# Four chained attention layers: first layer's scores as float32r stacks, masks added in VectorE's maximum, three layers' outputs laid dense by DMA, new step order

**Trace summary.** How to read it: one execution, slowest core, us unless ns; L and a number is a source line. 1 busy time by engine, 2 the same in 40 slices (tenths; PEclk the granted TensorE clock), 3 DMA queues, 4 the chain that set the end, 5 groups by cost and what they waited for, 6 DMA issues and landing times.

```text
span 2738.8 us, 59469 instructions
## 1 busy us (share of the span) xinstructions
PE 2564.0 (94%) x23424; PEld 1944.6 (71%) x23424; DVE 1839.7 (67%) x3835; ACT 1349.9 (49%) x2001; POOL 942.9 (34%) x1158
## 2 busy tenths in 40 slices
PE   7999999989999999988888888989999899999998
PEld 4777777667777778766665665666676668888877
DVE  4666666586666665677767777888878885555552
ACT  0333333344444444444445565666666565555543
POOL 0011111144444443344434565566443342222220
PEclk7999999999999999999999999999999999999999
DMA  3220100122111111122222222222322221111110
GB/s 93 73 74 26 33 26 22 51 72 69 57 57 61 63 57 42 66 86 75 74 82 84 89 76 73 70 74 72 128 87 86 78 84 65 65 67 66 61 61 13
DMA packets 125932, 181.67 MB, mean 66 GB/s; under 512 B 39657, under 2 KB 45977, under 8 KB 125466
## 3 DMA queue, kind: packets, MB, share of 16 engines
q1 hardware_dynamic: 105178, 174.97, 18.5%
q0 software_dynamic: 20480, 2.91, 0.8%
HBM read 40.12 MB, written 4.19 MB: 16 GB/s over the span
## 4 chain that ended last, share of the span: by engine, by line
PE 80%; DVE 9%; ACT 6%; issue 3%; SPq 1%; DMA 1%; POOL 0%; ACTq 0%; DVEq 0%
PE ps_pv L759 11%; PE ps_nat L567 10%; PE ps_st L588 8%; PE ps_misc L855 8%; PE ps_misc L681 5%; PE ps_misc L791 4%; ACT pt L922 4%; PE ps_misc L718 3%; PE ps_misc L824 3%; PE ps_nat L571 3%; PE ps_misc L770 2%; PE ps_misc L826 2%; PE ps_misc L825 2%; DVE mx L1139 2%; PE ps_st L592 2%
## 5 line engine op out<-in xcount | busy, mean ns | idle before, releaser
L922 ACT ACTIVATE pt<-ps_st 128x1024 f32<-128x1024 f32 (+1 forms) x768 | 758.5, 988 | 633.6 <-PE ps_st L592 277.7
L1139 DVE TENSOR_REDUCE mx<-ps_nat 128x4 f32<-128x1024 f32 x640 | 781.8, 1222 | 411.9 <-PE ps_nat L567 283.7
L1260 POOL DMA_DIRECT2D q_st<-shifts_t x640 | 378.9, 598 | 676.4 <-DVE shifts_t L1154 675.6
L588 PE MATMUL ps_st<-q_st,k_st 64*128 64x256 f32 (+1 forms) x2560 | 325.3, 332 | 91.6 <-ACT pt L922 90.2
L759 PE MATMUL ps_pv<-pt,vaug 128*32 128x256 f32 (+1 forms) x6144 | 374.5, 386 | 0.0
L588 PEld LDWEIGHTS ps_st<-q_st,k_st 64*128 64x128 f32 x2560 | 195.2, 187 | 245.6 <-issue 171.3
L1292 POOL TENSOR_TENSOR xn<-xn,tiles 128x512 f32<-128x512 f32 x128 | 163.8, 1280 | 556.7 <-DVE xn L993 313.7
L567 PE MATMUL ps_nat<-k_st,q_st 64*128 64x256 f32 (+1 forms) x2560 | 270.9, 287 | 24.3 <-DVE mx L1139 15.2
L759 PEld LDWEIGHTS ps_pv<-pt,vaug 128*32 128x32 f32 x6144 | 183.9, 113 | 130.2 <-issue 22.1
L1284 POOL TENSOR_TENSOR rstd<-var,half_pow 128x2 f32<-128x2 f32 x144 | 101.6, 709 | 464.4 <-DVE var L989 463.4
L855 PE MATMUL ps_misc<-weights,hT 128*128 128x256 f32 x1024 | 235.5, 381 | 0.0
(11 more groups left out here) (141 smaller groups left out, 4609.2 us busy)
## 6 DMA issues: line engine op xcount, KB each, us to landing
k_st<-qk SPq DMA_DIRECT2D x480, 128.0 KB, 2.1
q_st<-qk SPq DMA_DIRECT2D x480, 128.0 KB
q_st<-shifts_t POOLq DMA_DIRECT2D x640, 4.0 KB, 1.7
weights<-in_weights SPq DMA_DIRECT2D x19, 512.0 KB, 4.6
cT<-in_ctx_t SPq DMA_DIRECT2D x32, 256.0 KB, 2.8
cn<-in_ctx SPq DMA_DIRECT2D x32, 256.0 KB, 2.8
xT<-in_x_t SPq DMA_DIRECT2D x16, 256.0 KB, 4.1
xn<-in_x SPq DMA_DIRECT2D x16, 256.0 KB, 2.7
```

Of the source, the lines that this page charges most:

```text
L588: return nc.tensor.matmul(ps_st[:, j, kh, 0:S - q0], lhs, rhs, start=kh == first, stop=last)
L922: nc.scalar.activation(pt[:, g % PT_SLOTS, :, 0:used], ps_st[:].rearrange("p j a b -> p j (a b)")[:, :, 0:used], ACT.Exp, scale=SCALE).the ...
L1139: last = nc.vector.reduce_max(out, ps_nat[:], AX)
L1260: nc.gpsimd.dma_start(rows[:, b], shifts_t[32 * b:32 * b + 32, i, :]).then_inc(split_in[rot][i], 16)
```

**Old kernel.**

| measure | before |
|---|---|
| median of 3 runs | 2727.22 us (2725.37 to 2733.98) |
| profiled execution, its span | 2738.8 us |
| TensorE (PE) matmuls busy | 2564.0 us, 94% |
| VectorE (DVE) busy | 1839.7 us, 67% |
| ScalarE (ACT) busy | 1349.9 us, 49% |
| GpSimd (POOL) busy | 942.9 us, 34% |
| chain that ended last | PE 80%, DVE 9%, ACT 6%, issue 3%, SPq 1%, DMA 1% |

**Computes.**

```python
def _L0_xattn_ref(q, k, v, attn_mask, pad_mask, ...):            # A0
    qp = (q @ Wq.T + bq).reshape(-1, H, seq, HD)                 # heads are slices of the flat rows, not of the features
    ...
    scores = jnp.einsum('bhqd,bhkd->bhqk', qp, kp)
    scores = jnp.where(pad_mask == 0, -jnp.inf, scores)
    scores = jnp.where(attn_mask == 0, -jnp.inf, scores)
    attn = jax.nn.softmax(scores / sqrt(HD), axis=-1)
    out = jnp.einsum('bhqk,bhkd->bhqd', attn, vp).reshape(-1, seq, D)
    y = x + (out @ Wo.T + bo)
    ...                                                          # layer norm
x = _L0_xattn_ref(x, ctx_1024, ctx_1024, ...)   # A0
x = _L1_xattn_ref(x, ctx_1024, ctx_1024, ...)   # A1, then a feed-forward of 1024 with tanh
x = _L2_xattn_ref(x, ctx_1024, ...)             # A2 (causal, on x itself), A3 (on the context), feed-forward of 256
x = _L3_xattn_ref(x, ctx_1024, ctx_1024, ...)   # A4 (on x itself), A5 (on the context), feed-forward of 1024
```

**Patch.**

- A0's q and k are now split into a high (ScalarE copy, float32r) and a low part (GpSimd subtraction) and laid by DMA into the same 64-row stacks as the others, so its scores are float32r matmuls as well; its padding penalty is a stack row.
- In A0 and A2 the "nat" masks are no longer added by matmuls. VectorE instead runs, for each pair, four tensor_tensor_reduce instructions (add the mask, take the maximum), one for each head and half of the queries: over 256 keys in A0, over 128 or 256 in A2. The masks of the "st" orientation stay matmuls.
- In A1, A4 and A5 the transposes "otr" and "ott" and their copies are gone. The values are laid so that numerator and denominator columns alternate, DMAs ("odm") pick the numerators from ote into ot and the denominators into den, VectorE inverts den, it goes to a buffer in DRAM ("rst") and comes back spread over the partitions into on ("rld"), and VectorE multiplies ot by on ("oml"). The output projection's weights are reordered on the host.
- All steps have new time stamps (one of the six lists of each kind is shown, A0 before the scores and A4 after them), and the splitting of weights (WSP) too.

```diff
-PEN, SHIFT = HD, HD + 1
...
+HI_SLOT = 2
...
+DENSE = (1, 4, 5)
+NUM, DEN = slice(0, 2 * HD, 2), 1
...
-    0: [("ldt", 0, -15.8), ("pq", 0, -9.85), ("pk", 0, -6.7), ("pen", 0, -6.05), ("pk", 1, -5.5),
-        ("pq", 1, -3.6), ("pvv", 0, 0.2), ("pvt", 0, 5.9), ("pvt", 1, 6.55)],
...
+    0: [("ldt", 0, -13.44), ("pq", 1, -13.42), ("pk", 1, -11.77), ("pq", 0, -11.46), ("pk", 0, -10.24),
+        ("qhi", 0, -8.46), ("qlo", 0, -7.19), ("khi", 0, -5.48), ("pen", 0, -5.28), ("klo", 0, -4.59),
+        ("qin", 0, -4.38), ("kin", 0, -3.51), ("qin", 1, -2.4), ("pen", 1, -1.24), ("kin", 1, 0.17),
+        ("pvv", 0, 0.31), ("pvt", 0, 6.01), ("pvt", 1, 6.46)],
...
-    4: [("otr", 0, 15.6), ("otr", 1, 17.95), ("ott", 0, 18.5), ("opr", 0, 20.8), ("lnA", 0, 24.9),
-        ("lnB", 0, 37.8)],
...
+    4: [("odm", 0, 13.13), ("odm", 1, 13.67), ("rcp", 0, 18.12), ("rst", 0, 19.22), ("rld", 0, 19.74),
+        ("oml", 0, 21.51), ("opr", 0, 22.78), ("lnA", 0, 25.48), ("lnB", 0, 40.24)],
...
-WSP = {1: (10, 4, 2), 2: (-38, 3, 8), 4: (-32, 3, 8), 5: (-32, 4, 8)}
+WSP = {1: (11, 4, 3), 2: (-37, 3, 8), 4: (-35, 3, 8), 5: (-21, 4, 11)}
...
-        q, k = qk0[:, 0], qk0[:, 1]
+        raw = [[qk0[:, c, r] for c in range(2)] for r in range(2)]
...
-                        if n >= B + 2:
+                        c = "qin kin".split().index(kind)
+                        if n >= 2:
                             sp.wait_ge(st_done, nth(("st", n - 2, 4 * i + 3)))
-                        elif n == B and i == 0:
+                        else:
                             sp.wait_ge(rows_in, 64)
-                        hi, lo = (part[i:P:2, rot, 0 if kind == "qin" else 1] for part in (upper, lower))
-                        if kind == "qin":
-                            wait_out(sp, ("pq", n, 0))
-                            dst, parts, done = q_st[:, rot, 4 * i:4 * i + 4].bitcast(F32), (hi, hi, lo), q_in[rot][i]
-                            if n == B and i == 0:
-                                sp.wait_ge(zeros_made, 2)
+                        dst, done = (q_st, k_st)[c][:, rot, 4 * i:4 * i + 4].bitcast(F32), (q_in, k_in)[c][rot][i]
+                        if c == 0:
+                            sp.wait_ge(zeros_made, 2)
                             sp.dma_start(dst[HI_R:P:LO_R - HI_R], zeros[:].unsqueeze(1).to_broadcast([4, 4, S])).then_inc(done, 16)
-                        else:
-                            wait_out(sp, ("pk", n, 0))
-                            dst, parts, done = k_st[:, rot, 4 * i:4 * i + 4].bitcast(F32), (hi, lo, hi), k_in[rot][i]
-                        for part, src in enumerate(parts):
+                        if a == 0:
+                            sp.wait_ge(high_made[c], n + 1)
+                            sp.wait_ge(low_made[c], n + 1)
+                            hi, lo = (part[GROUP * i:GROUP * i + GROUP:2] for part in (high[c].bitcast(F32), raw[1 - rot][c]))
+                        else:
+                            wait_out(sp, ("pq pk".split()[c], n, 0))
+                            hi, lo = (part[i:P:2, rot, c] for part in (upper, lower))
+                        for part, src in ((0, hi), (1 + c, hi), (2 - c, lo)):
                             sp.dma_start(dst[part:P:STEP], src).then_inc(done, 16)
...
-                        sp.dma_start(k[PEN:P:SLOT, n % ROT],
-                                     pen_row[u:u + 1, :].unsqueeze(1).to_broadcast([1, H, S])).then_inc(pad_in[rot], 16)
+                        sp.dma_start(k_st[PEN_R:P:GROUP, rot, 4 * i:4 * i + 4].bitcast(F32),
+                                     pen_row[u:u + 1, :].unsqueeze(1).to_broadcast([1, 8, S])).then_inc(pen_in[rot][i], 16)
...
+                    elif kind == "odm":
...
+                        sp.wait_ge(ote_ready, nth(("pvout", n, i)))
...
+                        if a == 5 and u > 0:
+                            sp.wait_ge(xF_split, nth(("xfl", n - 1, 0), lambda m, j: attention(m) == 5))
+                        sp.dma_start(ot[GROUP * i:GROUP * i + GROUP], ote[0:P:2, i]).then_inc(o_in[i], 16)
+                        sp.dma_start(den[GROUP * i:GROUP * i + GROUP, :], ote[DEN:P:SLOT, i]).then_inc(den_in, 16)
+                    elif kind == "rst":
+
+                        sp.wait_ge(den_inverted, nth(("rcp", n, 0)))
+                        sp.dma_start(t["kept"][rot], den[:]).then_inc(den_kept, 16)
+                    elif kind == "rld":
+
+                        sp.wait_ge(den_kept, 16 * nth(("rst", n, 0)))
+                        spread = t["kept"][rot].unsqueeze(1).to_broadcast([2 * QUADS, HD, 2 * S])
+                        sp.dma_start(on[:].rearrange("p c s -> p (c s)"), spread).then_inc(den_spread, 16)
                     elif kind == "store":
...
                 def nat_part(e, j, hf):
 
                     _, n, p = e
-                    g, c = 2 * (p % 2) + j, p // 2
                     keys = (hf + 1) * P if attention(n) == 2 else S
-                    if attention(n) == 0:
-                        lhs = q[SLOT * g:SLOT * g + PEN + 1, n % ROT, c, hf * P:(hf + 1) * P]
-                        rhs = k[SLOT * g:SLOT * g + PEN + 1, n % ROT, c, 0:keys]
-                    else:
-                        lhs = q_st[GROUP * j:GROUP * j + GROUP, n % 2, p, hf * P:(hf + 1) * P]
-                        rhs = k_st[GROUP * j:GROUP * j + GROUP, n % 2, p, 0:keys]
-                    last = hf == 1 and attention(n) not in (0, 2)
-                    return nc.tensor.matmul(ps_nat[:, j, hf, 0:keys], lhs, rhs, start=hf == 0, stop=last)
-
-                def nat_mask(e, j, hf):
-                    if attention(e[1]) == 0:
-                        return nc.tensor.matmul(ps_nat[:, j, hf, :], ident_b[:], mask0[:, hf, :], start=False, stop=hf == 1)
-                    return nc.tensor.matmul(ps_nat[:, j, hf, hf * P:(hf + 1) * P], ident_b[:], causal[:],
-                                            start=False, stop=hf == 1)
+                    lhs = q_st[GROUP * j:GROUP * j + GROUP, n % 2, p, hf * P:(hf + 1) * P]
+                    rhs = k_st[GROUP * j:GROUP * j + GROUP, n % 2, p, 0:keys]
+                    return nc.tensor.matmul(ps_nat[:, j, hf, 0:keys], lhs, rhs, start=hf == 0, stop=hf == 1)
...
 
                 def scores(nat, st):
 
-                    apart = (nat is None or attention(nat[1]) > 0) and (st is None or attention(st[1]) > 0)
                     if st:
                         need_st(st)
-                    if nat and not apart:
-                        need_nat(nat)
-                    for half in range(2):
-                        for j in range(2):
-                            if nat and not apart:
-                                last_nat = nat_part(nat, j, half)
-                        for j in range(2):
-                            if st:
+                        for half in range(2):
+                            for j in range(2):
                                 last_st = st_part(st, j, 1 - half if attention(st[1]) == 2 else half)
-                        if half == 1:
-                            if nat and not apart and attention(nat[1]) not in (0, 2):
-                                last_nat.then_inc(nat_done, 1)
-                            if st and attention(st[1]) not in (0, 2):
-                                last_st.then_inc(st_done, 1)
-                    if nat and apart:
+                        if attention(st[1]) not in (0, 2):
+                            last_st.then_inc(st_done, 1)
+                    if nat:
                         need_nat(nat)
                         for half in range(2):
                             for j in range(2):
                                 last_nat = nat_part(nat, j, half)
-                        if attention(nat[1]) != 2:
-                            last_nat.then_inc(nat_done, 1)
-                    if nat and attention(nat[1]) in (0, 2):
-                        for j in range(2):
-                            for hf in range(2):
-                                last_nat = nat_mask(nat, j, hf)
                         last_nat.then_inc(nat_done, 1)
...
                             for kh in range(2):
                                 q0 = kh * P if a == 2 else 0
                                 for j in range(4):
-                                    s = 8 * i + 4 * c + j
-                                    at_p = (n * PAIRS + s // 2) % PT_SLOTS
+                                    if a == 0:
+                                        p, m = 4 * i + 2 * c + j % 2, j // 2
+                                        s = 4 * (p % 4) + 2 * i + m
+                                    else:
+                                        p, m = 4 * i + 2 * c + j // 2, j % 2
+                                        s = 2 * p + m
+                                    at_p = (n * PAIRS + p) % PT_SLOTS
                                     last = nc.tensor.matmul(ps_pv[32 * j:32 * j + 32, c, q0:S], vaug[:, rot, kh, s, :],
```

(91 more changed lines are left out.)

186 lines of the change are left out of this document (95 added, 91 removed).

**Effect.** The kernel now needs 4.3% less time.

The changed kernel takes 2612.86 us (2611.88 to 2613.53, 4 runs) against 2727.64 us; the ratio is 0.9572 (0.9556 to 0.9587), so it is about 115 us faster. The profiled execution has a span of 2610.1 us against 2738.8.

A forecast was written before the change was run, and what follows sets the result against it. The prediction took TensorE to bound A0, A1 and A5, with A2 and A4 mixing TensorE with score buffer waits. Gains of 75 (A0), 25 (A2), 60 (A1 and A5) and 20 (A4) summed to 180 us: 2547 us, range 2480 to 2630.

The forecast's parts named there:

- TensorE sets the pace in A0, A1 and A5: Whole stages before the change: TensorE busy 481.22 of 492 us in A0, 494.53 of 510 in A1, 491.51 of 504 in A5.
- What leaves TensorE, 271 us: A0, A1, A2, A4, A5: nat masks 80.6 and 51.4 us, output path transposes some 90, A0's scores 49; together 271 us.
- 90 us were said: A1, A4 and A5: half of 120.9 us of ote transposes, with 29.8 us of back transposes, leaves TensorE.
- 49 us: A0's scores: saved if they run at the other float32r scores' busy time, 114 and 132 ns each against 147.
- The dearer maximum: VectorE in A0 and A2: tensor_tensor_reduce priced like a product, 424 ns over 256 elements, 286 over 128; A0 217 us against 156.
- the slower case: VectorE in A0 and A2: tensor_tensor_reduce takes twice the product's time, kernel some 2840 us; slower by over 0.3% given 0.05.
- A0 gains 75: A0: TensorE falls to about 352 us, VectorE rises to about 368; imperfect overlap gives 417 us for 492.
- A2 gains 25: A2: TensorE falls from 369.73 to 318 us, VectorE rises from 277.86 to 319; of 51 us, 25 counted.
- A1 and A5 get 60 in full: A1 and A5: the 60 us of output path transposes leaving TensorE all shorten the kernel.
- steps of slack: Output path of A1, A4 and A5: the new DMAs and the DRAM round trip have slack, so no cost was counted.
- A4 gains 20: A4, mixing TensorE work with waits for single score buffers: 20 of 30 us of removed transposes shorten the kernel.

**Why the prediction's direction and range were right and its size was not.**

The kernel got 115 us faster, as an additive split of the runs shows: A0's float32r stacks with the new step order gave some 57 us (with the other two parts undone the ratio to before was 0.979, interval 0.9748 to 0.9833), of which some 21 belong to the order in A2 and A3, the output path without transposes 38 to 44 (undoing it raised the ratio by 0.0161, and by 0.0139 where the masks were undone too), and the masks moved into VectorE's maximum about 20 (2632.59 us with them back on TensorE; by the ratio 16 where the output path was undone too). The main cause is TensorE time that was taken away where TensorE set the pace: its busy time fell by 211 us (2564.0 to 2352.8). Putting the transposes of the output path back made it 2429.3 us and the kernel 43 us slower. Not all of the 211 us is work that was removed: the new order alone, in A2 and A3 of the old kernel, took TensorE's busy time to 2544.4 us. The prediction said 180 us, for a time of 2547 us in a range of 2480 to 2630; the measured 2612.86 us lies in the upper part of the range, 66 us above the forecast. Step by step:

**TensorE sets the pace in A0, A1 and A5: right for the kernel before.** A1, whose VectorE work hardly changed, lost 36 us of busy TensorE and 37 us of length; putting 37 us of masks back on TensorE made A0 18.7 us longer (11.6 where the output path was undone too). In A5 it holds less well: 20 us of transposes put back cost 8.6.

**What leaves TensorE, 271 us: mis-sized.** This is the step that failed first: 271 us were said, and TensorE's busy time fell by 211, with the new order counted in. It took each group's busy time as its price. The masks of A0 have a group of 80.6 us, but with them back TensorE was busy for only 37 us more; those of A2 have 51.4 us, and 12 came back. For the output path 90 us were said, and undoing it put back 22 us in A1, 25 in A4 and 20 in A5. A group's busy time is the union of its records' spans, in which other groups' matmuls run too: three matmul groups of A5's feed-forward in the changed kernel start one after the other some 0.12 us apart, and each record lasts 0.28 us. This overlap is not confined to matmuls on different rows or columns of the array, since the masks' 128 by 128 matmuls have it as well (512 of 282 ns each in 80.6 us of busy time). The trace of the kernel before already shows it; these are groups of its A0, 13 to 518 us:

```profile
L567 PE MATMUL ps_nat<-qk 17*128 17x256 f32 x1024 | 150.6, 412 | 10.1 <-ACT pt L922 6.1 <-DVE mx L1139 2.9
L588 PE MATMUL ps_st<-qk 18*128 18x256 f32 x968 | 138.9, 404 | 0.0
...
L592 PE MATMUL ps_st<-on,ident_b 128*128 128x256 bf16 x484 | 73.5, 275 | 0.0
```

With the 80.6 us of the nat masks, four groups have 444 us, and the eight next ones 249 more, in a stage in which TensorE was busy for 490 in all. For the scores the prediction compared times per record, 147 ns against 114 and 132, for 49 us. But the float32 score matmuls have two records each (1024 for the 512 that the code issues), and the float32r ones have one. In A0 the nat group fell from 150.6 to 58.5 us:

```profile
L589 PE MATMUL ps_nat<-k_st,q_st 64*128 64x256 f32 x516 | 58.5, 305 | 23.0 <-DVE mx L1137 23.0
```

The busy time of the stage fell by 64 us through stacks and order together, where 49 were said for the stacks: the wrong count of records and the busy time taken as a price pull in opposite directions, and that the two sizes are near each other is luck.

**The dearer maximum: right in kind, priced too low.** One tensor_tensor_reduce over 256 elements was priced at 424 ns, as a product. It is two instructions and took 200.0 + 72.2 us for 512, which is 532 ns, 1.25 times the product and not the twice of the slower case. VectorE was busy for 88 to 90 of 100 us in the middle of A0, and the dearer maximum is part of what A0 and A2 now wait for: with the maximum taken over unmasked scores, all else being the same, A0 shrank by 20.3 us and A2 by 24.0 and the kernel took 2567.52 us. So in A2 the move of the masks paid nothing: with them back on TensorE A2 took 389.6 us, against 388.9, and with the output path undone in both 397.8 against 401.5.

**A0 gains 75: it gained 54.** 12 to 19 by the masks (463.7 us against 482.4 with them back on TensorE, and 465.5 against 477.1 with the output path undone in both), and the rest by stacks and order, which were not parted. Even with the maximum taken over unmasked scores A0 took 443.4 us, a gain of 75: the forecast would have needed the masks in the maximum to cost nothing.

**A2 gains 25: it gained 22, for another reason.** The old kernel with nothing but the new time stamps in A2 and A3 had an A2 of 397.3 us for 410.9, and an A3 of 399.3 for 410.1; undoing the output path of A1, A4 and A5 made A2 12.6 us longer. The masks gave 0.7, which is nothing within the noise. The prediction gave the step order no weight, and it was worth about 21 us in those two stages.

**A1 and A5 get 60 in full: they got 40, nearly all in A1, and half of that not by the output path.** With the old output path in the changed kernel A1 took 490.3 us, so the path gave 19.3 of A1's 37.2; the other 18 (508.2 to 490.3) came with the rest of the change and were not parted. In A5 the path gave 8.6, and the rest of the change took some 5 back (495.0 us with the old output path, 489.6 before). The prediction called the round trip free, "steps of slack". In A5 it isn't. The product waits in VectorE's queue until a store to DRAM and a load from it have both landed. That cost VectorE 79 us of standing, 65 of them in A5 and the tail, and the maxima behind it stood too, so TensorE waited for the score buffer, 13.5 us in A5. With the load made independent and earlier, which leaves out the division by the right denominators, that wait was 1.4 us, A5 took 472.3 us instead of 486.4 and the kernel 2589.97. In A1, where only 4.6 us of such waits stood, undoing the path put 22 us back on TensorE and cost 19.3, so the path paid there nearly in full. "DMA: Bandwidth & Descriptors" of the Trainium skill (section "Anatomy of one DMA — SWDGE (gpsimd) path") puts a fixed cost of about 2.0 us on a DMA issued from GpSimd's queue, most of it the receipt of the write. The round trip here runs on SyncE's queue, so it does not test that figure; it took 2.78 us from the store's issue to the load's, and 4.63 more to the product.

**A4 gains 20: it gained 4.** The output path was worth 13.1 us there. With both parts undone, A4 took 348.9 us against 339.2 before, so the rest of the change, such as the new order, cost about 10; which part of it was not tried.

**What to carry to other kernels.**

The busy time of a group of matmuls is no price: in every case here less left TensorE with the group (37 us for 80.6, 12 for 51.4). Compare the sum of the groups with the stage's busy time first, and when two data types are compared, count the records that one matmul leaves. Before a round trip through DMA is called hidden, look at which in-order engine takes its result and what stands behind that instruction in its queue; in A5 an earlier, independent load was worth 14 us, and the whole detour 9. Work moved from TensorE to VectorE can be paid back within the stage: in A2, where VectorE was busy for 281 of 411 us before, moving the masks gained nothing, and in A0, with 313 of 505, it gained 12 to 19. Try a new order on the old kernel by itself: it was worth 21 us here.

**What the runs showed of the hardware.**

- A tensor_tensor_reduce from PSUM took 453 ns (A0) and 465 ns (A2) over 256 and 314 ns over 128 elements for its main instruction, and 141 ns more for the accumulator's read.
- The float32 score matmuls of the old A0 left two records each in the trace (1024 for 512 matmuls), the float32r ones one.
- One VectorE instruction was stretched fivefold. The second tensor_scalar of A5's context normalisation took 2253 to 2262 ns in nine units, and 409 to 440 ns in the others. In the nine, GpSimd was issuing its DMAs when it began and ran a tensor_tensor (1.30 us) before it ended:

```profile
2299.43 2.26 DVE L988 TENSOR_SCALAR cn<-cn,mv,rstd 128x256 f32<-128x256 f32 x1
2300.23 1.30 POOL L1285 TENSOR_TENSOR xn<-xn,tiles 128x512 f32<-128x512 f32 x1
```

"SBUF — State Buffer" of the Trainium skill (section "SBUF: two separate sides") describes a port pair that GpSimd shares with those VectorE instructions that run in a two-port mode or have two SBUF inputs: whichever starts first has it for its whole instruction, and the other waits. The kernel before is in keeping with that. Where GpSimd's tensor_tensor was under way or began within 0.01 us, this tensor_scalar took 1256 to 1453 ns (13 of them); where it began 0.16 us later or GpSimd had nothing to do, 404 to 409 ns (19). The nine long ones are not explained by it alone, since VectorE's instruction began 0.80 us before GpSimd's tensor_tensor and still ended 0.16 us after it; whether the DMA issues before it count was not tried.
